# One kernel of convolution, attention and routed experts: GpSimd's queue is rearranged and the expert weights are copied by GpSimd

## Chip, cores and metric

The kernel runs on one core of a Trainium2 chip. The metric is the device time of one execution in microseconds (us), the median of several runs. The engines are TensorE (PE in the profile), VectorE (DVE), ScalarE (ACT), GpSimd (POOL) and SyncE (SP), which issues DMAs only. "Image i" counts from 0.

## What is computed

The input is 16 images of 192 channels by 32 x 32 pixels, float32. Three layers follow each other:

```
xn  = layernorm over the whole image(x) * g + b
Q,K,V = depthwise 3x3(grouped 1x1(xn))          # 8 heads of 24 channels
x   = W_f . (V softmax(K^T Q / alpha)) + b_f + xn
t   = tokens(x)                                  # 1024 tokens of 192
t  += proj(proj(causal_softmax(q k^T / sqrt(32)) v))   # 6 heads of 32, on layernorm(t)
s   = softmax(layernorm(t) . gate)               # 4 experts, the best 2 of each token
t  += sum over the two experts of weight * (gelu(t' W1 + b1) W2 + b2)   # 192 -> 768 -> 192
```

The output is t, back in the layout of the input.

## The kernel before

One program of 16 image stages and then one expert stage of 67 blocks. Five engines each have one instruction stream, written out by hand; semaphores tie them together. Each engine works strictly in the order of its stream, so an instruction that waits holds up all behind it.

**An image stage.** SyncE loads nine shifted copies of the padded image into `ring`; TensorE forms the convolution from them (`conv`), then the channel attention (`channel_products`, `attention_transpose`, `mixing`), and adds input and mixed values per chunk of 128 tokens, k = 0 to 7: `input_and_first_heads(i, k)` and `last_heads(i, k)`. VectorE takes each chunk out (`channel_mixed`) and gathers its statistics (`first_stats`). After four chunks GpSimd raises the variance to the power -1/2, `token_rstd(i, 0)` at L708, after eight `token_rstd(i, 1)`. VectorE normalizes (`normed`, L974), TensorE transposes (`norm_transposes`, L1690), and forms queries and keys (L1707) and values (L1715). Queries and keys are in fp32 split in a high and a low part; `load_keys` and `load_queries` restack them by DMA from `QKh` and `QKl` into `KS` and `QS` in three waves (tokens 0 to 255, 256 to 511, 512 to 1023) and two halves of the heads (j = 0 and 1). SyncE loads the keys of all waves and the queries of wave 2; GpSimd loads the queries of waves 0 and 1.

Then come 48 units (query chunk qc 0 to 7, head h 0 to 5). For each: TensorE scores (L1746), VectorE's maximum (L1004), ScalarE's exponential (L1445), TensorE's transposes (L1758), and the copy of up to 512 columns of them into `PT[h]`: by ScalarE (L1459) for the first four key chunks and by VectorE (L1017) for the others. The list `Passage` says who copies which piece. Per query chunk VectorE inverts the row sums, GpSimd spreads them (`inverse_wide`, L720 and L721), and TensorE transposes the result (`norms`, L1798), two units into the next chunk. `PT` lies over `QKh` and `QKl`, so who writes it first has to wait for the loads out of them (`stacks_loaded`).

While image i is in its first part, VectorE works out the routing of image i - 1 (`route`, seven steps); when the slots are known (L1161), GpSimd sends its 1024 normalized tokens to the experts' rows in DRAM: `send`, 16 indirect DMAs (L733) of 128 rows, two per chunk. In GpSimd's stream of an image stand, in this order: three chunks of sends, `token_rstd(i, 0)`, two, `token_rstd(i, 1)`, one, the six query loads of wave 0, two chunks of sends, the six of wave 1, two bias additions (L739), then `inverse_wide` of the eight chunks. SyncE issues in parallel.

**The expert stage.** Each of the 67 blocks is 512 rows of one expert, read from a table. `load_weights(r)` (SyncE, L578) copies the expert's first-layer weights, 128 x 3072 values or 1.5 MB, from `w_all` to `cur[r % 2]` by a DMA inside SBUF. A block has six steps j. Step n: TensorE's `up` (L1943, five products), ScalarE's two gelus (L1568, L1569), VectorE's low part `low_part` (L1332, g_lo = g - g_hi, semaphore `lo_sb`), TensorE's `down` (L1959 with g_hi, L1964 with g_lo). VectorE takes the answers out (`answer`), SyncE stores them. `UNIT_OF` names the blocks in which a unit of 512 output tokens is finished (blocks 9 and 10, 13 and 14, and so on): GpSimd fetches its rows by eight indirect DMAs (`fetch`, L799) two blocks earlier, after the copy of the biases (`copy_biases`, L785), and VectorE adds them (`combine`, from step 5 of the block before).

Of the kernel before, what the change touches and what calls it, by code (L numbers as in the profile page):

```python
# [19 lines left out]
def hybrid_block_kernel(nc, x, ln_g, ln_b, conv_w, conv_bias_row, conv_taps, conv_bias, alpha_rows, w_f_t, b_f,  # L20
# [50 lines left out]
    with ExitStack() as ctx:  # L71
# [188 lines left out]
        def sems(text):  # L260
# [28 lines left out]
        bcur_sb, xT_ps, xT_hi, xT_lo, up_ps, gelu_sb, lo_sb, down_ps, acc_ps, y_acc, yrow_sb = sems(  # L289
            "bcur_sb xT_ps xT_hi xT_lo up_ps gelu_sb lo_sb down_ps acc_ps y_acc yrow_sb")  # L290
        outT_ps, outs_sb, comb = sems("outT_ps outs_sb comb")
        xgt_ld = [sem(f"xgt_ld{n}") for n in range(3)]
        cur_ld = [sem(f"cur_ld{n}") for n in range(2)]
# [118 lines left out]
        class Passage:  # L412
            def __init__(self, with_image):
                self.pieces, self.of, self.stat = [], [[] for _ in SOFT], {}
                taken = {"act": 0, "dve": 0}
                for n, (qc, h) in enumerate(SOFT):
                    for k0 in range(0, qc + 1, TPC):
                        eng = "dve" if k0 else "act"
                        taken[eng] += 1
                        self.of[n].append(len(self.pieces))  # L420
                        self.pieces.append((eng, taken[eng], k0, min(TPC, qc + 1 - k0)))
                    if with_image and n in STAT_UNITS:
                        self.stat[STAT_UNITS.index(n)] = len(self.pieces)
                        self.pieces.append(("stat", STAT_UNITS.index(n), 0, 0))
# [68 lines left out]
        def _(sp):  # L493
# [32 lines left out]
            for i in range(B):  # L526
# [7 lines left out]
                for j in range(2):  # L534
                    load_keys(sp, 0, j, 0, QKh)
                    load_keys(sp, 0, j, 1, QKh)
                sp.wait_ge(qk_lo, NQ * i + PAIR_GROUPS)
                for j in range(2):
                    load_keys(sp, 0, j, 2, QKl)
                for j in range(2):  # L540
# [33 lines left out]
            def load_weights(r):  # L574
                expert = sp.value_load(tab[0:1, r:r + 1], min_val=0, max_val=E - 1)
                if r >= 2:
                    sp.wait_ge(up_ps, J * (r - 1))
                sp.dma_start(cur[r % 2][:, :].bitcast(F32), w_all[:, bass.ds(expert, 1), 0:4 * W1L].rearrange("p e f -> p (e f)").bitcast(F32)  # L578
                             ).then_inc(cur_ld[r % 2], 16)

# [30 lines left out]
            sp.wait_ge(w_split, 1)  # L611
            sp.wait_ge(table_sb, 1)
            load_weights(0)
# [3 lines left out]
            for r in range(NBLK):  # L617
                if r + 1 < NBLK:
                    load_weights(r + 1)
# [22 lines left out]
        def _(pool):  # L642
# [99 lines left out]
            for i in range(B):  # L742
                unpad_image(pool, i)
                if i:
                    send(i - 1, 0, 3)
                token_rstd(i, 0)
                if i:
                    send(i - 1, 3, 5)
                token_rstd(i, 1)
                if i:  # L750
                    send(i - 1, 5, 6)
                pool.wait_ge(qk_hi, NQ * i + PAIR_GROUPS)
                for j in range(2):
                    load_queries(g, 0, j, 0, QKh)
                    load_queries(g, 0, j, 2, QKh)
                pool.wait_ge(qk_lo, NQ * i + PAIR_GROUPS)
                for j in range(2):
                    load_queries(g, 0, j, 1, QKl)
                if i:
                    send(i - 1, 6, NC)  # L760
# [20 lines left out]
            def copy_biases(r):  # L781
                expert = pool.value_load(tab[0:1, r:r + 1], min_val=0, max_val=E - 1)
# [5 lines left out]
            def fetch(u):  # L788
# [7 lines left out]
                for kk in range(TPC):  # L796
# [6 lines left out]
            copy_biases(0)  # L803
            for r in range(NBLK):
                if r + 1 < NBLK:
                    copy_biases(r + 1)
                if r + 2 in UNIT_OF:
                    fetch(UNIT_OF[r + 2])
            for u in range(len(UNITS)):
                if finish_block(u) >= NBLK + 2:  # L810
                    fetch(u)
# [3 lines left out]
        def _(dve):  # L815
# [190 lines left out]
            def blocks_out(i, n):  # L1006

                qc, h = SOFT[n]
                for t in passage(i).of[n]:
                    eng, count, k0, nb = passage(i).pieces[t]  # L1010
                    if eng == "dve":
# [3 lines left out]
                        if n == H * TPC:  # L1015
                            stacks_loaded(dve, i, 2)
# [568 lines left out]
        def _(pe):  # L1585
# [237 lines left out]
            for i in range(B):  # L1823
# [25 lines left out]
                for k in range(4):  # L1849
                    last_heads(i, k)  # L1850
                input_and_first_heads(i, 5)
                for k in range(4, 6):
# [79 lines left out]
            def up(n):  # L1932
# [3 lines left out]
                if j == 0:  # L1936
                    pe.wait_ge(cur_ld[r % 2], 16 * (r // 2 + 1))
# [111 lines left out]
```

## Time and profile before

| | before |
|---|---|
| median of 3 runs | 3473.9 us (3473.06 to 3475.16) |
| profiled execution, its own time | 3473.06 us |
| its span | 3471.1 us |
| TensorE busy | 3123.2 us (90%) |
| VectorE busy | 2233.4 us (64%) |
| ScalarE busy | 1877.9 us (54%) |
| GpSimd busy | 893.4 us (26%) |

A span runs from the profile's first instruction to its last. The busy time of TensorE is the union of pipelined instructions whose ends are modelled, so busy is not the same as at its peak. The image stages end near 2350 us, the expert blocks run from 2399 to 3427 us. "PEclk" is the granted clock of TensorE, 1.00 for 2.4 GHz and 0.50 for 1.2 GHz. In brackets behind a row of a timeline stands the idle time of the engine before the instruction, and what ended it; "issue" is time for which the profile shows no releaser.

### The profile page before, as it was taken

How to read it: one execution, taken by the hardware profiler on the slowest of the kernel's cores; microseconds unless marked ns; L12 is line 12 of the kernel's file. 1: busy time of each engine (PE TensorE's matmuls, PEld its weight loads, DVE VectorE, ACT ScalarE, POOL GpSimd, SP SyncE). 2: the span in 40 equal slices, each digit the busy share in tenths (PEclk: the TensorE clock that was granted, in tenths of full speed). 3: DMA queues.
4: the chain of work that ended last, by engine and by line, in shares of the span. 5: the costliest groups of instructions: out<-in, count | busy, mean ns of one | idle time of the engine just before them, and what ended most of it. 6: DMA issues, size and time to landing. Idle time of an engine off the chain costs nothing. (4 is left out here: it accounts for less than half of the span.)

```text
span 3471.1 us, 72484 instructions
## 1 busy us (share of the span) xinstructions
PE 3123.2 (90%) x26642; PEld 2375.7 (68%) x26642; DVE 2233.4 (64%) x5739; ACT 1877.9 (54%) x3996; POOL 893.4 (26%) x1214
## 2 busy tenths in 40 slices
PE   4998898998988989889898898984999999999995
PEld 1666666666665666656666566663888888888885
DVE  3776677667776777767766677673555555555654
ACT  0646466464563654736647456462555555555553
POOL 2131303313123032230331313302032232323223
PEclk9999999999999999999999999986999999999997
DMA  7545345453454444643545445423576766767664
GB/s 178 140 122 148 110 118 135 128 138 106 123 153 120 127 114 115 170 118 108 137 121 149 110 122 142 120 74 111 174 214 207 224 214 206 222 205 219 213 205 128
DMA packets 250372, 519.82 MB, mean 150 GB/s; under 512 B 70919, under 2 KB 152775, under 8 KB 240377
## 3 DMA queue, kind: packets, MB, share of 16 engines
q1 hardware_dynamic: 212126, 444.13, 45.4%
q0 software_dynamic: 33792, 69.25, 6.9%
q8 instruction: 217, 3.56, 0.4%
q10 hardware_dynamic: 4107, 1.81, 0.3%
q14 instruction: 130, 1.06, 0.1%
HBM read 242.82 MB, written 117.71 MB: 104 GB/s over the span
## 5 line engine op out<-in xcount | busy, mean ns | idle before, releaser
L1004 DVE TENSOR_REDUCE minus_max<-ps 128x1 f32<-128x128 f32 (+7 forms) x768 | 572.0, 750 | 343.6 <-PE ps L1748 323.7
L1445 ACT ACTIVATE p_sb<-ps,minus_max 128x128 f32<-128x128 f32 (+7 forms) x768 | 569.2, 741 | 56.5 <-DVE minus_max L1004 51.2
L1758 PE MATMUL ps<-ident,p_sb 128*128 128x128 f32 x3456 | 551.7, 286 | 41.7 <-ACT p_sb L1445 14.7
L1332 DVE TENSOR_TENSOR g_lo<-g,g_hi 128x512 fp32r<-128x512 f32 x402 | 282.6, 703 | 369.6 <-ACT g_hi L1569 369.6
L1568 ACT ACTIVATE g<-ps,bcur 128x512 f32<-128x512 f32 x402 | 277.0, 689 | 428.3 <-PE ps L1943 427.2
L1459 ACT ACTIVATE PT<-ps 128x512 f32<-128x512 f32 (+3 forms) x768 | 396.9, 517 | 162.7 <-PE ps L1758 153.3
L1758 PEld LDWEIGHTS ps<-ident,p_sb 128*128 128x128 f32 x3456 | 383.5, 146 | 96.4 <-ACT p_sb L1445 32.1
L1746 PE MATMUL ps<-KS,QS 96*128 96x512 f32 (+3 forms) x1152 | 410.4, 415 | 29.0 <-ACT p_sb L1445 25.7
L1959 PE MATMUL ps<-w_all,g_hi 128*128 x1608 | 434.4, 351 | 0.2 <-issue 0.2
L1623 PE MATMUL ps<-ring,wconv 125*32 125x512 f32 (+1 forms) x3072 | 357.7, 606 | 16.6 <-DMA ring<-padded_scratch 16.6
L733 POOL DMA_INDIRECT routed_rows<-xhat,slot x256 | 253.6, 991 | 374.9 <-issue 374.9
L799 POOL DMA_INDIRECT got<-expert_rows,slot x256 | 258.2, 1009 | 326.7 <-issue 265.7
L720 POOL COPY inverse_wide<-inverse_sums 128x192 f32<-128x192 f32 x128 | 44.7, 349 | 1111.1 <-DVE inverse_sums L1025 1111.1
L1964 PE MATMUL ps<-w_all,g_lo 128*128 x1608 | 292.8, 263 | 0.0
L1964 PEld LDWEIGHTS ps<-w_all,g_lo 128*128 128x128 f32 x1608 | 289.0, 188 | 2.2 <-DVE g_lo L1332 0.3
L1959 PEld LDWEIGHTS ps<-w_all,g_hi 128*128 128x128 f32 x1608 | 263.4, 190 | 23.1 <-issue 0.5
L1569 ACT ACTIVATE g_hi<-ps,bcur 128x512 fp32r<-128x512 f32 x402 | 273.8, 681 | 0.0
L1943 PE MATMUL ps<-X_hi,cur 128*128 128x512 f32 x804 | 264.8, 410 | 7.8 <-ACT g_hi L1569 5.7
L1746 PEld LDWEIGHTS ps<-KS,QS 96*128 96x128 f32 x1152 | 206.5, 203 | 82.3 <-ACT p_sb L1445 47.8
L1943 PE MATMUL ps<-X,cur 128*128 128x512 f32 x804 | 249.4, 391 | 0.0
L1623 PEld LDWEIGHTS ps<-ring,wconv 125*32 125x32 f32 (+1 forms) x3072 | 92.1, 111 | 209.8 <-issue 195.7
L1017 DVE COPY PT<-ps 128x128 f32<-128x128 f32 (+3 forms) x384 | 184.9, 481 | 68.1 <-PE ps L1758 68.1
(278 smaller groups left out, 5531.7 us busy)
## 6 DMA issues: line engine op xcount, KB each, us to landing
ring<-padded_scratch SPq DMA_DIRECT2D x576, 204.0 KB
cur<-w_all SPq DMA_DIRECT2D x67, 1536.0 KB, 7.2
routed_rows<-zero_rows SPq DMA_DIRECT2D x67, 384.0 KB, 5.0
xgt<-routed_rows SPq DMA_DIRECT2D x67, 384.0 KB, 4.3
expert_rows<-y_rows SPq DMA_DIRECT2D x67, 384.0 KB, 3.0
padded_scratch<-xpad SPq DMA_DIRECT2D x32, 435.0 KB, 3.4
x_sb<-x SPq DMA_DIRECT2D x16, 768.0 KB
KS<-QKh SPq DMA_DIRECT2D x128, 96.0 KB, 2.3
```

The source lines that it names most:

```text
L1004: v.tensor_reduce(nmx[:, qc, h:h + 1], score_place(n), AX, ALU.max, negate=True).then_inc(mx_sb, 1)
L1332: v.tensor_tensor(g_lo[:, n % 2, :], g32[:, n % 2, :], g_hi[:, n % 2, :].bitcast(F32), ALU.subtract).then_inc(lo_sb, 1)
L1445: a.activation(p_sb[n % NP][:, 0:P * (qc + 1)], score_place(n), ACT.Exp, bias=nmx[:, qc, h:h + 1], accum_out=ls[:, qc, h:h + 1]).then_inc( ...
L1459: a.activation(PT[h][:, k0:k0 + nb, :], bank(pass_bank(t))[:, 0:P * nb].rearrange("p (k q) -> p k q", q=P), ACT.Copy).then_inc(PT_act, 1)
L1568: a.activation(g32[:, n % 2, :], bank(n % 2), ACT.Gelu, bias=b1)
L1569: a.activation(g_hi[:, n % 2, :], bank(n % 2), ACT.Gelu, bias=b1).then_inc(gelu_sb, 1)
L1623: last = t.matmul(bank(2 * (r % 2) + nh)[W * j:W * (j + 1), :], wconv[s][0:KROWS[s], h, c0:c0 + W], rhs, start=s == 0, stop=s == 1, skip_g ...
L1746: t.matmul(o[:, k0:k0 + keys], QS[0:96, qc // TPC, h, P * (qc % TPC):P * (qc % TPC + 1)], KS[0:96, h, k0:k0 + keys], start=True, stop=k0 + ...
L1758: last = t.transpose(bank(pass_bank(piece))[:, P * k:P * (k + 1)], p_sb[n % NP][:, P * (k0 + k):P * (k0 + k + 1)], ident[:, :])
L1943: last = t.matmul(bank(n % 2), w[:, W1L * part + P * j:W1L * part + P * (j + 1)], act_part[:, :], start=m == 0, stop=m == 4)
L1959: t.matmul(bank(acc_bank(r, tt))[:, 0:2 * C], g_hi[:, n % 2, P * tt:P * (tt + 1)], w2j, start=j == 0, stop=False, skip_group_check=True)
L1964: last = t.matmul(bank(acc_bank(r, tt))[:, 0:C], g_lo[:, n % 2, P * tt:P * (tt + 1)], w2j[:, 0:C], start=False, stop=j == J - 1, skip_grou ...
```

## The change

Five edits:

- The expert weights are copied by GpSimd: eight `tensor_copy` of 128 x 384 per block, two after each of the first four low parts of the block before. TensorE waits for `cur_sb` in place of `cur_ld`; SyncE's `load_weights` is gone. The eight gathers of a unit are spread: chunks 0 and 1 at the end of the block two before the one that finishes it, chunk 2 and chunk 3 between the copies of the block before.
- GpSimd's sends in an image: chunks 0 to 4 ahead of `token_rstd(i, 0)`, 5 and 6 ahead of `token_rstd(i, 1)`, 7 behind it; none behind the query loads.
- The three wave-0 query loads of j = 0 go from GpSimd to SyncE.
- The PT copies of heads 1 and 4 in query chunks 0 to 3 go from ScalarE to VectorE.
- TensorE issues `input_and_first_heads(i, 5)` after `last_heads` of chunks 0 and 1 and not after chunks 0 to 3.

```diff
-        cur_ld = [sem(f"cur_ld{n}") for n in range(2)]
...
-                        eng = "dve" if k0 else "act"
+                        eng = "dve" if k0 or (not wide_unit(n) and h % 3 == 1) else "act"
...
@@ sync
                     load_keys(sp, 0, j, 1, QKh)
+                load_queries(sp, 0, 0, 0, QKh)
+                load_queries(sp, 0, 0, 2, QKh)
                 sp.wait_ge(qk_lo, NQ * i + PAIR_GROUPS)
                 for j in range(2):
                     load_keys(sp, 0, j, 2, QKl)
+                load_queries(sp, 0, 0, 1, QKl)
...
-            def load_weights(r):
-                expert = sp.value_load(tab[0:1, r:r + 1], min_val=0, max_val=E - 1)
-                if r >= 2:
-                    sp.wait_ge(up_ps, J * (r - 1))
-                sp.dma_start(cur[r % 2][:, :].bitcast(F32), w_all[:, bass.ds(expert, 1), 0:4 * W1L].rearrange("p e f -> p (e f)").bitcast(F32)
-                             ).then_inc(cur_ld[r % 2], 16)
...
@@ gpsimd
                 if i:
-                    send(i - 1, 0, 3)
+                    send(i - 1, 0, 5)
                 token_rstd(i, 0)
                 if i:
-                    send(i - 1, 3, 5)
+                    send(i - 1, 5, 7)
                 token_rstd(i, 1)
                 if i:
-                    send(i - 1, 5, 6)
+                    send(i - 1, 7, NC)
                 pool.wait_ge(qk_hi, NQ * i + PAIR_GROUPS)
-                for j in range(2):
-                    load_queries(g, 0, j, 0, QKh)
-                    load_queries(g, 0, j, 2, QKh)
+                load_queries(g, 0, 1, 0, QKh)
+                load_queries(g, 0, 1, 2, QKh)
                 pool.wait_ge(qk_lo, NQ * i + PAIR_GROUPS)
-                for j in range(2):
-                    load_queries(g, 0, j, 1, QKl)
-                if i:
-                    send(i - 1, 6, NC)
+                load_queries(g, 0, 1, 1, QKl)
...
+            def copy_weights(r, expert, parts):
+                for n in parts:
+                    part = slice(W1L // 2 * n, W1L // 2 * (n + 1))
+                    g.tensor_copy(cur[r % 2][:, part], w_all[:, bass.ds(expert, 1), part].rearrange("p e f -> p (e f)")
+                                  ).then_inc(cur_sb, 1)
...
-            def fetch(u):
+            def fetch(u, chunks):
...
-            copy_biases(0)
-            for r in range(NBLK):
-                if r + 1 < NBLK:
-                    copy_biases(r + 1)
-                if r + 2 in UNIT_OF:
-                    fetch(UNIT_OF[r + 2])
+            expert = pool.value_load(tab[0:1, 0:1], min_val=0, max_val=E - 1)
+            copy_weights(0, expert, range(8))
+            copy_biases(0, expert)
+            for r in range(NBLK - 1):
+                expert = pool.value_load(tab[0:1, r + 1:r + 2], min_val=0, max_val=E - 1)
+                pool.wait_ge(lo_sb, J * r + 1)
+                copy_weights(r + 1, expert, (0, 1))
+                if r + 1 in UNIT_OF:
+                    fetch(UNIT_OF[r + 1], (2,))
+                pool.wait_ge(lo_sb, J * r + 2)
+                copy_weights(r + 1, expert, (2, 3))
+                copy_biases(r + 1, expert)
+                if r + 1 in UNIT_OF:
+                    fetch(UNIT_OF[r + 1], (3,))
+                pool.wait_ge(lo_sb, J * r + 3)
+                copy_weights(r + 1, expert, (4, 5))
+                pool.wait_ge(lo_sb, J * r + 4)
+                copy_weights(r + 1, expert, (6, 7))
                 if r + 2 in UNIT_OF:
-                    fetch(UNIT_OF[r + 2])
+                    fetch(UNIT_OF[r + 2], (0, 1))
...
@@ vector
-                        if n == H * TPC:
-                            stacks_loaded(dve, i, 2)
+                        if n in (1, 2 * H + 1, H * TPC):
+                            stacks_loaded(dve, i, (1, 2 * H + 1, H * TPC).index(n))
...
@@ tensor
-                for k in range(4):
-                    last_heads(i, k)
+                last_heads(i, 0)
+                last_heads(i, 1)
                 input_and_first_heads(i, 5)
-                for k in range(4, 6):
+                for k in range(2, 6):
                     last_heads(i, k)
...
                 if j == 0:
-                    pe.wait_ge(cur_ld[r % 2], 16 * (r // 2 + 1))
+                    pe.wait_ge(cur_sb, 8 * (r + 1))
```

## Rows read from the trace of the kernel before

**Rows 1.** Windows by stage: length, busy of each engine, PEclk, DMA share, GB/s.

```profile
245.00:2350.00 2105.00, 1906.18 (x18923) 1340.15 (x18923) 1473.69 (x3977) 1178.70 (x2787) 543.80 (x783) 0.96 0.47 126
2600.00:2900.00 300.00, 297.77 (x1751) 265.52 (x1752) 175.48 (x392) 175.86 (x293) 83.07 (x94) 1.00 0.71 215
```

**Rows 2.** Waits of TensorE in the image stages: total us, times, longest.

```profile
PE ps L1798 <- POOL inverse_wide L721: 81.3, 21, 6.5
```

**Rows 3.** Timeline of GpSimd in image 7: start us, duration us.

```profile
1085.79 1.10 POOL L733 DMA_INDIRECT routed_rows<-xhat,slot  x1 [16.88 <-issue]
...
1092.28 0.96 POOL L733 DMA_INDIRECT routed_rows<-xhat,slot  x1 [0.30 <-issue]
1095.51 1.04 POOL L708 TENSOR_TENSOR rstd<-rstd,minus_half 128x4 f32<-128x4 f32 x1 [2.27 <-DVE rstd L965]
...
1099.75 0.96 POOL L733 DMA_INDIRECT routed_rows<-xhat,slot  x1 [1.96 <-issue]
...
1121.46 3.63 POOL L739 TENSOR_TENSOR t_sb<-t_sb,bproj_bc 128x784 f32<-128x784 f32 x2
...
1125.33 0.23 POOL L721 COPY inverse_wide<-inverse_sums 128x64 f32<-128x64 f32 x1
```

**Rows 4.** Timeline of TensorE in image 7, where it waits.

```profile
1098.19 0.98 PE L1690 MATMUL ps<-ident,xhat 128*128 128x128 f32 x7 [0.60 <-DVE xhat L974]
...
1125.61 0.69 PE L1798 MATMUL ps<-ident,inverse_wide 128*128 128x128 f32 x2 [4.94 <-POOL inverse_wide L721]
```

**Rows 5.** Windows, first score to third norm transpose: images 0, 1, 15.

```profile
123.57:137.10 13.53, 11.28 (x102) 7.60 (x100) 9.46 (x27) 11.21 (x46) 3.60 (x6) 1.00 1.05 239
258.55:279.33 20.78, 14.97 (x103) 10.18 (x101) 9.92 (x28) 11.20 (x46) 8.91 (x13) 0.75 0.90 228
...
2243.96:2263.56 19.60, 14.26 (x103) 9.56 (x101) 7.69 (x23) 11.01 (x46) 9.47 (x14) 0.74 0.97 261
```

**Rows 6.** The chain that ended last, in the last 16 sends.

```profile
2371.18 4.16 issue
```

**Rows 7.** The costliest groups: the PT copies of ScalarE and of VectorE.

```profile
L1459 ACT ACTIVATE PT<-ps 128x512 f32<-128x512 f32 (+3 forms) x768 | 396.9, 517 | 162.7 <-PE ps L1758 153.3
...
L1017 DVE COPY PT<-ps 128x128 f32<-128x128 f32 (+3 forms) x384 | 184.9, 481 | 68.1 <-PE ps L1758 68.1
```

**Rows 8.** Window of query chunk 3 in image 8, norm transpose to norm transpose.

```profile
1284.50:1293.70 9.20, 8.39 (x99) 6.32 (x95) 7.88 (x15) 8.12 (x20) 0.53 (x2) 1.00 0.01 3
```

**Rows 9.** Timeline of SyncE in image 7: four key loads.

```profile
1105.18 2.56 SPq L346 DMA_DIRECT2D KS<-QKh  x4
```

**Rows 10.** Groups of GpSimd: busy us, mean ns.

```profile
L720 POOL COPY inverse_wide<-inverse_sums 128x192 f32<-128x192 f32 x128 | 44.7, 349 | 1111.1 <-DVE inverse_sums L1025 1111.1
...
L310 POOL COPY xn<-xpad 96x1024 f32<-96x1024 f32 x32 | 32.3, 1037 | 0.1
```

**Rows 11.** Timelines: first g_lo of blocks 8 and 9, first up of 9 and 10.

```profile
2523.29 0.68 DVE L1332 TENSOR_TENSOR g_lo<-g,g_hi 128x512 fp32r<-128x512 f32 x1
...
2535.43 0.65 PE L1943 MATMUL ps<-X_hi,cur 128*128 128x512 f32 x2
...
2538.42 0.68 DVE L1332 TENSOR_TENSOR g_lo<-g,g_hi 128x512 fp32r<-128x512 f32 x1
...
2551.38 0.65 PE L1943 MATMUL ps<-X_hi,cur 128*128 128x512 f32 x2
```

**Rows 12.** Timeline of GpSimd: a unit's eighth gather mid-stage, and at the end.

```profile
2530.06 0.95 POOL L799 DMA_INDIRECT got<-expert_rows,slot  x1 [7.87 <-issue]
...
3447.02 0.94 POOL L799 DMA_INDIRECT got<-expert_rows,slot  x1 [2.26 <-issue]
```

**Rows 13.** Timeline in block 10: a GpSimd copy beside g_lo, and its reader.

```profile
2556.73 0.35 POOL L785 COPY bcur<-wb_all 128x198 f32 x1 [8.30 <-DVE y_rows L1356]
2556.79 0.83 DVE L1332 TENSOR_TENSOR g_lo<-g,g_hi 128x512 fp32r<-128x512 f32 x1 [0.23 <-ACT g_hi L1569]
...
2558.40 0.36 PE L1964 MATMUL ps<-w_all,g_lo 128*128 x2
```

More of the change, by code:

```diff
@@ L287, in hybrid_block_kernel @@
         SENT = 16 * 2 * NC
-        bcur_sb, xT_ps, xT_hi, xT_lo, up_ps, gelu_sb, lo_sb, down_ps, acc_ps, y_acc, yrow_sb = sems(
-            "bcur_sb xT_ps xT_hi xT_lo up_ps gelu_sb lo_sb down_ps acc_ps y_acc yrow_sb")
+        cur_sb, bcur_sb, xT_ps, xT_hi, xT_lo, up_ps, gelu_sb, lo_sb, down_ps, acc_ps, y_acc, yrow_sb = sems(
+            "cur_sb bcur_sb xT_ps xT_hi xT_lo up_ps gelu_sb lo_sb down_ps acc_ps y_acc yrow_sb")
         outT_ps, outs_sb, comb = sems("outT_ps outs_sb comb")
         xgt_ld = [sem(f"xgt_ld{n}") for n in range(3)]
-        cur_ld = [sem(f"cur_ld{n}") for n in range(2)]
         yrow_st = [sem(f"yrow_st{n}") for n in range(2)]
@@ L610, in _ @@
             sp.wait_ge(t_st, 16 * B)
-            sp.wait_ge(w_split, 1)
-            sp.wait_ge(table_sb, 1)
-            load_weights(0)
             sp.wait_ge(sent, SENT * B)
@@ L617, in _ @@
             for r in range(NBLK):
-                if r + 1 < NBLK:
-                    load_weights(r + 1)
                 if r + 1 in UNIT_OF:
@@ L779, in _, with copy_biases @@
             pool.wait_ge(table_sb, 1)
-            def copy_biases(r):
-                expert = pool.value_load(tab[0:1, r:r + 1], min_val=0, max_val=E - 1)
+            def copy_weights(r, expert, parts):
[3 more added lines that the diff above has]
+                                  ).then_inc(cur_sb, 1)
+            def copy_biases(r, expert):
                 if r >= 2:
@@ L795, in fetch @@
                     pool.wait_ge(comb, 2 * TPC * (u - 1))
-                for kk in range(TPC):
+                for kk in chunks:
                     for a in range(2):
@@ L801, in fetch @@
                                              ).then_inc(got_ld[u % 2], 16)
-            copy_biases(0)
-            for r in range(NBLK):
-                if r + 1 < NBLK:
-                    copy_biases(r + 1)
+            expert = pool.value_load(tab[0:1, 0:1], min_val=0, max_val=E - 1)
[16 more added lines that the diff above has]
+                copy_weights(r + 1, expert, (6, 7))
                 if r + 2 in UNIT_OF:
-                    fetch(UNIT_OF[r + 2])
+                    fetch(UNIT_OF[r + 2], (0, 1))
+            assert not {NBLK, NBLK + 1} & set(UNIT_OF)
             for u in range(len(UNITS)):
                 if finish_block(u) >= NBLK + 2:
-                    fetch(u)
+                    fetch(u, range(TPC))
         @block.vector
```

## Prediction

> **What bounds the kernel now.** I read the profile in the order of its stages. The busy share by stretch comes first [rows 1]: through the images TensorE is busy 1906 of 2105 us, and through the expert blocks 297.8 of 300. So the expert stage is TensorE's own pace, and an edit there can only lose time, while the image stage has some 200 us of idle TensorE. The list of waits says who owns it [rows 2]: 81.3 us go to the transposes at L1798, which wait for `inverse_wide` from GpSimd, some 5.2 us in each of the 15 images that have rows to send (the rest of the 21 are short). The timeline of GpSimd in image 7 shows why [rows 3], and TensorE's beside it what it costs [rows 4]: 16 indirect sends of the image before, 12 query loads and two bias additions stand in one queue, `inverse_wide` ends at 1125.6, and TensorE idles 4.94 us before it. The same queue also serves `token_rstd(i, 0)`: it starts at 1095.51, after GpSimd itself had waited 2.27 us for VectorE, so it isn't late, and TensorE waits only 0.60 us at L1690 for what hangs on it.
>
> Windows from an image's first score to the third norm transpose (the one of chunk 1) give the whole price [rows 5]. Image 0 has nothing to send: 13.53 us at full clock. Images 1 and 15 take 20.78 and 19.60 at mean clocks of 0.75 and 0.74: their stall is followed by a stretch at the lower level, 1.2 GHz. Such a window costs (20.78 + 19.60)/2 - 13.53 = 6.7 us more than image 0's, some 5 of it the wait and the rest the clock; over the fifteen images the mean is a little lower, and I take 6.5.
>
> **The change, part by part.**
>
> *The wait at L1798 goes.* Behind `token_rstd(i, 1)` GpSimd loses three query loads and two sends, and two more move ahead of it. In [rows 3] the sends' pitch is (1092.28 - 1085.79)/5 = 1.3 us, so four sends less behind the first query loads are 5.2 us, and three loads at GpSimd's own issue are more than 1. The wait was 5.2. That is enough: -6.5 x 15 = -98 us. The lower bound of the gain is zero, if what comes below delays GpSimd by as much; it doesn't, since TensorE is delayed with it.
>
> *A wait at L1690 comes.* `send(i-1, 0, 5)` puts ten sends ahead of `token_rstd(i, 0)` where six were. What releases the first send (the slots, at 1085) doesn't move. The sixth send ends at 1093.24; four more at 1.3 us end at 1098.3. But the eighth send of an image isn't issued at that pitch: at 1099.75 GpSimd has idled 1.96 us instead of 0.30. In the last burst of 16 this happens too, 4.16 us before the eighth [rows 6]. With 1.7 us for it the tenth ends at 1100.0, and `token_rstd(i, 0)` starts 4.45 us later than 1095.51. Queued behind it in GpSimd: the sends 5 to 7 and the second rstd, which then is on time; waiting for it: VectorE's `normed(i, 0)`, and then TensorE's norm transposes, which have nothing to do in between. So TensorE idles 0.60 + 4.45 = 5.05 us there: +4.45 x 15 = +67 us. Bounds: 2.8 a time without the long wait (+42), 4.7 with it at 2 us (+70).
>
> *The clock.* Five us of idle is what preceded the low stretches of [rows 5], so I expect one after the new wait also. There the work is dense (the matrix products of queries, keys and values), where the scores of small chunks hid part of the loss. In [rows 5] image 1 ran at 0.75 for 20.78 us, that is 10.4 us at the lower level, image 15 10.2, part of it in the wait. Seven us of dense work at half speed lose 3.5, less what the conversions of T hide in the first few us: I take 2.5, +37 us; bounds 0 and 3.5 (+52).
>
> *PT copies from ScalarE to VectorE.* Eight of 48 per image go over (heads 1 and 4 of chunks 0 to 3), 517 and 481 ns each by the two engines' means [rows 7]. In chunk 3's window [rows 8] ScalarE is busy 8.12, TensorE 8.39 and VectorE 7.88 of 9.20. Two full copies on VectorE (about 0.7 each, estimated from the mean of smaller ones) make it 9.3, so that chunk doesn't gain and may lose; the three smaller chunks may gain up to TensorE's idle, 0.8 each at most. Sum -0.3 an image, -5 us; bounds -25 and +24 (VectorE sets the pace of chunk 3, 1.5 a time).
>
> *Query loads of wave 0, j = 0, to SyncE.* Three issues of 2.56/4 = 0.64 us [rows 9] stand between the key loads; the wave-1 keys behind them slip by 1.9 us. The values of tokens, which TensorE works through before the first score, cover it: 0, and +1 us an image if that cover were gone. *last_heads reordered*: chunks 2 and 3 reach VectorE somewhat later; their statistics feed the same `token_rstd(i, 0)`, which now waits for sends: 0.
>
> *Expert weights by eight GpSimd copies in place of a DMA.* A copy of 384 columns lies between 349 ns at 192 and 1037 at 1024 [rows 10]: 0.51. Eight are 4.1 us a block. They must be done when TensorE starts the next block: from the first g_lo's end (2523.97) to that start (2535.43) are 11.46 us, and in the block after 12.28 [rows 11]. A plain block is safe. In the block before a finished unit GpSimd also has the bias copy (0.35) and four gathers (4 x 1.3 = 5.2). One gather in eight waits long: 7.87 us in the middle, 2.26 at the end, where no weights are in flight [rows 12]. The weights leave the queues, so I take 2.26, 2.0 more than usual: 4.1 + 0.35 + 5.2 + 2.0 = 11.6, 0.2 late. Then come four gathers of the second unit (5.2), the next block's copies start 11.6 + 5.2 - 15.1 = 1.7 late, and end at 13.3 against 12.28: 1.0 late, less where the long wait falls elsewhere. About 1 us for each of 15 pairs of units, +15 us; bounds 0 and +50. SyncE's queue, without the weight loads, only gets shorter. The first block's copies (4.1 us) lie under the X transposes, and the 4.16 us of [rows 6], with a weight load in flight, become 2: -2 us.
>
> The copies also meet VectorE. Beside a bias copy of 0.35 us g_lo took 0.83 us against 0.68 [rows 11, 13]; TensorE used it at 2558.40, 0.78 us after its end. Two copies in a row would have to hold it for that long before TensorE waits: 0. The Trainium skill, "SBUF — State Buffer", section "Who interferes with whom", says that a VectorE instruction with two SBUF inputs is shut out for the whole of a GpSimd instruction that reads SBUF if that one came first. That speaks against this change: by it g_lo would have been shut out nearly 0.3 us, where the row shows 0.15, and a copy of 0.51 us would hold it for up to that, still below the 0.78; two in a row would make it a wait (the fifth rival).
>
> **Sum** on the profiled execution's span of 3471.1: -98 + 67 + 37 - 5 + 15 - 2 = +14, so 3485. That execution's own time was 3473.06, 2 us above its span and 0.8 below the median of 3473.9: +14 on the median is 3488, which I predict.
>
> **Rivals.** *The clock stays up after the new wait.* For it: no stall at L1690 was ever this long, so nothing here shows its consequence. Against: every stall at L1798 of this size had one. -37: 3451; it decides once the wait stays short enough, wherever that is. *The eighth send isn't late*, since the three loads fewer shift what it waits for: delay 2.8 (67 becomes 42) and perhaps half the clock's loss: 3445; against: it is the same send in every image, and in a plain burst. *Sends don't hold up rstd at all* (a slot ready earlier): -98 - 5 + 15 - 2: 3384; nothing speaks for it. *The long gather wait isn't the weights'*: with 4 us instead of 2.3 in each of 30 units, +50: 3538. *Two copies in a row shut VectorE out*: 0.3 us in two steps of 67 blocks, +40: 3528. *VectorE sets chunk 3's pace*: +29 against my term: 3517. *The change only swaps one wait for another at the same price*: that is my forecast's lower part.
>
> **How the numbers follow.** My forecast, a swap of waits that ends slightly worse, 0.46 (own range 3465 to 3512). Clock stays up 0.12, eighth send in time 0.10, no delay at all 0.05, long gather waits 0.12, copies against VectorE 0.06, VectorE's pace 0.09. The bound of what can be told from no change is 0.2%, 7 us: 3467 to 3481. Faster: 0.12 + 0.10 + 0.05 and a fifth of my case, 0.09: 0.36. Same: 0.13. Slower: 0.51. Range 3440 to 3535: it leaves out the full gain and the far end of the gathers.
>
> **What would show it.** In the profile after: L1798's wait for GpSimd below 10 us in all; L1690's wait for xhat near 5 us in 15 images, 75 in sum; the tenth send's end near 15 us after the slots; a clock of about 0.75 in the 13 us behind the norm transposes; first score to third norm transpose near 13.5 us; TensorE waiting at L1943's successor for GpSimd's copies in every fourth block or two, 1 us at most; gathers' long waits near 2.3. The forecast is wrong if rstd isn't late (then faster by 2 to 3%), or if blocks start late for want of weights (then slower by more than 1.5%).

## The result, and the profile after

| | before | after |
|---|---|---|
| median | 3474.5 us (3473.06 to 3482.41, 4 runs) | 3536.25 us (3533.25 to 3541.68, 4 runs) |
| span of the profiled execution | 3471.1 us | 3529.7 us |
| last norm transpose of image 15 | 2342.8 us | 2365.6 us |
| first to last `up` product of the expert blocks | 1029.1 us | 1066.6 us |

The ratio is 1.0175, interval 1.0154 to 1.0195: slower, 1.25 us beyond the range's end. Of the 58.6 us that the span grew, 22.8 come in the image stages (forecast about 1), 37.5 in the expert stage (forecast 15), and 2.2 are won on the way from the one to the other (forecast 2).

The waits of TensorE in the changed kernel, image stages first (total us, times, longest). They answer to [rows 2]:

```profile
PE ps L1696 <- DVE xhat L980: 85.0, 16, 6.3
PE ps L1752 <- ACT p_sb L1451: 40.5, 89, 9.1
...
PE ps L1804 <- POOL inverse_wide L711: 15.4, 26, 0.9
PE ps L1752 <- DMA QS<-QKl: 14.6, 16, 1.5
...
PE ps L1949 <- issue: 38.9, 23, 2.1
```

The first row is the new wait at the norm transposes, and the third is what is left of the old one, in pieces of at most 0.9 us. The fourth and the last weren't there before: the first score of an image waits for a query load, and blocks of the expert stage start late. (L1696, L1752, L1804 and L1949 were L1690, L1746, L1798 and L1943.)

GpSimd in image 7, and TensorE behind it. It answers to [rows 3, 4]:

```profile
1090.22 1.10 POOL L723 DMA_INDIRECT routed_rows<-xhat,slot  x1 [17.10 <-issue]
...
1101.02 0.96 POOL L723 DMA_INDIRECT routed_rows<-xhat,slot  x1 [1.95 <-issue]
1102.29 0.96 POOL L723 DMA_INDIRECT routed_rows<-xhat,slot  x1 [0.31 <-issue]
1103.55 0.96 POOL L723 DMA_INDIRECT routed_rows<-xhat,slot  x1 [0.30 <-issue]
1104.54 1.05 POOL L698 TENSOR_TENSOR rstd<-rstd,minus_half 128x4 f32<-128x4 f32 x1
```

```profile
1107.21 0.47 PE L1696 MATMUL ps<-ident,xhat 128*128 128x128 f32 x1 [5.38 <-DVE xhat L980]
...
1125.46 0.30 PE L1752 MATMUL ps<-KS,QS 96*128 96x128 f32 x1 [0.43 <-DMA QS<-QKl]
...
1131.59 0.44 PE L1804 MATMUL ps<-ident,inverse_wide 128*128 128x128 f32 x2 [0.22 <-POOL inverse_wide L711]
```

The tenth send ends 14.3 us behind the start of the first, the eighth is the one that waits 1.95 us, and `token_rstd(i, 0)` follows without a gap.

Windows of the changed kernel (length, busy times, PEclk, DMA share, GB/s): first score to third norm transpose in images 1 and 15, query chunk 3 of image 8, and the first 6.8 us behind the new wait. The first two answer to [rows 5], the third to [rows 8]:

```profile
269.05:282.12 13.07, 11.03 (x100) 7.62 (x100) 10.33 (x31) 9.77 (x40) 1.05 (x4) 1.00 0.88 196
2267.13:2281.63 14.50, 13.52 (x100) 9.26 (x100) 9.00 (x28) 9.96 (x40) 1.04 (x4) 0.76 0.93 212
1288.39:1298.09 9.70, 8.30 (x96) 6.29 (x95) 8.63 (x17) 7.57 (x18) 0.53 (x2) 1.00 0.01 2
...
1106.69:1113.49 6.80, 6.28 (x18) 4.62 (x19) 5.67 (x19) 1.79 (x3) 4.47 (x6) 0.51 0.17 58
```

GpSimd in blocks 8 and 9 of the expert stage, from the first low part of block 8 on, and the first product of the blocks behind them. It answers to [rows 11, 12]:

```profile
2541.61 0.95 POOL L770 CAST cur<-w_all 128x384 fp32r x2 [1.73 <-DVE g_lo L1338]
2542.75 0.97 POOL L790 DMA_INDIRECT got<-expert_rows,slot  x1 [0.20 <-issue]
2544.03 0.95 POOL L790 DMA_INDIRECT got<-expert_rows,slot  x1 [0.30 <-issue]
2544.98 0.96 POOL L770 CAST cur<-w_all 128x384 fp32r x2
2545.88 0.82 POOL L776 COPY bcur<-wb_all 128x198 f32 x1
2546.86 0.98 POOL L790 DMA_INDIRECT got<-expert_rows,slot  x1 [0.17 <-issue]
2551.08 0.95 POOL L790 DMA_INDIRECT got<-expert_rows,slot  x1 [3.24 <-DVE g_lo L1338]
2552.03 2.31 POOL L770 CAST cur<-w_all 128x384 fp32r x4
...
2558.30 0.95 POOL L790 DMA_INDIRECT got<-expert_rows,slot  x1 [0.30 <-DVE g_lo L1338]
2559.25 1.43 POOL L770 CAST cur<-w_all 128x384 fp32r x2
...
2569.32 2.31 POOL L770 CAST cur<-w_all 128x384 fp32r x4
```

```profile
2554.45 0.69 PE L1949 MATMUL ps<-X_hi,cur 128*128 128x512 f32 x2 [1.83 <-issue]
...
2571.74 0.70 PE L1949 MATMUL ps<-X_hi,cur 128*128 128x512 f32 x2 [1.69 <-issue]
```

The page shows no releaser for these two, but each starts 0.1 us behind the end of the eighth copy, and so do all 30 late blocks. Such a pair comes 15 times: the first is late by 0.3 to 1.9 us (mean 1.05), the second by 1.6 to 2.1 (mean 1.72), 41.6 us in sum.

### The profile page after: what moved, and what is told of

It reads as the page before. It is cut to its first block and busy times, and to the rows that moved or that the text cites. A ratio compares the mean times of both kernels' runs of the same rounds, so it can differ in the third digit from the quotient of the medians.

```text
span 3529.7 us, 73345 instructions
## 1 busy us (share of the span) xinstructions
PE 3125.3 (89%) x26642; PEld 2381.5 (67%) x26642; DVE 2337.5 (66%) x5867; ACT 1836.2 (52%) x3868; POOL 1145.8 (32%) x1702
## 3 DMA queue, kind: packets, MB, share of 16 engines
q14 instruction: 138, 1.13, 0.1%
## 5 line engine op out<-in xcount | busy, mean ns | idle before, releaser
L1764 PE MATMUL ps<-ident,p_sb 128*128 128x128 f32 x3456 | 542.6, 282 | 42.7 <-ACT p_sb L1451 17.8
L1338 DVE TENSOR_TENSOR g_lo<-g,g_hi 128x512 fp32r<-128x512 f32 x402 | 312.5, 777 | 327.6 <-ACT g_hi L1575 327.6
L1752 PE MATMUL ps<-KS,QS 96*128 96x512 f32 (+3 forms) x1152 | 404.2, 410 | 56.4 <-ACT p_sb L1451 40.5
L1764 PEld LDWEIGHTS ps<-ident,p_sb 128*128 128x128 f32 x3456 | 376.0, 143 | 96.3 <-issue 33.5
L1465 ACT ACTIVATE PT<-ps 128x512 f32<-128x512 f32 (+3 forms) x640 | 340.8, 532 | 159.7 <-PE ps L1764 151.7
L770 POOL CAST cur<-w_all 128x384 fp32r x536 | 281.2, 557 | 392.6 <-DVE g_lo L1338 392.3
L1949 PE MATMUL ps<-X_hi,cur 128*128 128x512 f32 x804 | 263.6, 409 | 43.1 <-issue 38.9
L1023 DVE COPY PT<-ps 128x512 f32<-128x512 f32 (+3 forms) x512 | 246.7, 482 | 71.7 <-PE ps L1764 71.0
L1752 PEld LDWEIGHTS ps<-KS,QS 96*128 96x128 f32 x1152 | 203.0, 200 | 108.7 <-ACT p_sb L1451 60.2
L1949 PE MATMUL ps<-X,cur 128*128 128x512 f32 x804 | 250.9, 394 | 0.0
```

What stands on the lines that cost most here:

```text
L770: g.tensor_copy(cur[r % 2][:, part], w_all[:, bass.ds(expert, 1), part].rearrange("p e f -> p (e f)")).then_inc(cur_sb, 1)
L1338: v.tensor_tensor(g_lo[:, n % 2, :], g32[:, n % 2, :], g_hi[:, n % 2, :].bitcast(F32), ALU.subtract).then_inc(lo_sb, 1)
L1465: a.activation(PT[h][:, k0:k0 + nb, :], bank(pass_bank(t))[:, 0:P * nb].rearrange("p (k q) -> p k q", q=P), ACT.Copy).then_inc(PT_act, 1)
L1752: t.matmul(o[:, k0:k0 + keys], QS[0:96, qc // TPC, h, P * (qc % TPC):P * (qc % TPC + 1)], KS[0:96, h, k0:k0 + keys], start=True, stop=k0 + ...
L1764: last = t.transpose(bank(pass_bank(piece))[:, P * k:P * (k + 1)], p_sb[n % NP][:, P * (k0 + k):P * (k0 + k + 1)], ident[:, :])
L1949: last = t.matmul(bank(n % 2), w[:, W1L * part + P * j:W1L * part + P * (j + 1)], act_part[:, :], start=m == 0, stop=m == 4)
```

## The experiments

All are compared with the kernel before in runs on the same chip (medians 3472.5 to 3477.0 us).

### One edit at a time

The order of the sends alone:

```diff
-                    send(i - 1, 0, 3)
+                    send(i - 1, 0, 5)
...
-                    send(i - 1, 3, 5)
+                    send(i - 1, 5, 7)
...
-                    send(i - 1, 5, 6)
+                    send(i - 1, 7, NC)
...
-                if i:
-                    send(i - 1, 6, NC)
```

> The kernel before with the new order of the sends alone (chunks 0 to 4, 5 and 6, 7, all ahead of the query loads, which all stay with GpSimd). The prediction's terms for it: -98 + 67 + 37 = +6 us. Theory A, from the two traces: image 0, which sends nothing, got 3.0 us longer in the changed kernel and the others 0.9, so the other edits cost some 3 us an image and the sends give back about 2: -30 us here. Rival B: the other edits cost images 1 to 15 less than image 0, and the swap of the waits is even: within 10 us of before. In both, TensorE waits about 5 us at the norm transposes in 15 images and not at the norms.

Measured: 3443.85 us, ratio 0.9921 (0.9904 to 0.9937), 30 us faster. The wait at the norm transposes is there (80.7 us, 16 times), the one at the norms isn't (11.8 us, longest 0.5). Per image of 1 to 14: 4.7 us lost ahead of the norm transposes, 0.6 between them and the first score, where part of the stretch runs at the low clock, and 7.4 won between the first score and the third norm transpose, which takes 12.7 us now.

The three query loads alone:

```diff
+                load_queries(sp, 0, 0, 0, QKh)
+                load_queries(sp, 0, 0, 2, QKh)
...
+                load_queries(sp, 0, 0, 1, QKl)
```

> The kernel before with the three wave-0 query loads of j = 0 issued by SyncE, nothing else. The prediction's term: 0. Theory A: TensorE waits for the last of them before the first score of an image as it did in image 0 of the changed kernel (1.5 us), so up to +24 us, less what GpSimd's shorter queue takes off the wait at the norms (three issues of about 1 us, so up to 3 us an image, -45): between -30 and +10 for the whole kernel, with image 0 slower by 1 to 1.7 us. Rival B: GpSimd's gain is all that shows: image 0 as before, -45 us.

Measured: 3419.25 us, ratio 0.9842 (0.9824 to 0.9861), 55 us faster, more than either theory gave. Image 0 waits 1.13 us at its first score; no later image does. The wait at the norms falls from 5.2 to 2.0 us:

```profile
PE ps L1799 <- POOL inverse_wide L724: 32.2, 21, 2.7
```

The period of images 1 to 14 falls by 3.4 us, of which 3.2 are the wait. So the edit that I costed at nothing was the best of the five by itself.

The PT copies alone (the line `eng = ...` and the waits for the loads), and the order of `last_heads` alone:

> The kernel before with the PT copies of heads 1 and 4 in query chunks 0 to 3 on VectorE, nothing else. The prediction's term: -5 us (bounds -25 and +24). Theory A, from image 0 of the changed kernel (first score to the norm transposes of chunk 3 longer by 2.2 us there): about 2 us an image, +30 us; where the wait at the norms hides some of it in the first chunk, +20. Rival B: the 2.2 us came of the late query load, and the copies are free: 0 to -5.

> The kernel before with the order of last_heads alone: input_and_first_heads(i, 5) after chunks 0 and 1. The prediction's term: 0, since it was covered by a late token_rstd(i, 0). Without that cover chunks 2 and 3 reach VectorE later by one group of products (about 1 us), and TensorE could wait that much at the norm transposes: 0 to +15 us. The rival: the order feeds VectorE more evenly, 0 to -10.

Measured: the copies 3495.84 us, ratio 1.0067 (1.0050 to 1.0083), 22 us slower. Chunk 2 takes 0.35 us longer and chunk 3 0.59, in every image but the last, 14 us together; most of the rest lies in chunks 0 and 1. The order of `last_heads` 3486.39 us, ratio 1.0034 (1.0021 to 1.0047), some 10 us slower: TensorE waits 1.31 us at the norm transposes in place of 0.61 (22.4 us in sum in the image stages), 0.7 more in each of 15 images.

The expert part alone:

> The kernel before with the expert part of the change alone: GpSimd's copies for the weights and the gathers spread. The prediction's term: +15 - 2 = +13 us. Theory A: the expert stage's +37.5 us and the -2 us of the way into it don't depend on the image stages: +35 us, image stages unchanged. Rival B: a part of it comes with the changed image stages: +13 to +25.

Measured: 3512.97 us, ratio 1.0119 (1.0099 to 1.0139), 39 us slower, with the waits at the block starts of the changed kernel (38.8 us under "issue") and the image stages as before.

### Edits together

The sends and the query loads; then all four edits of the image stages, with the weights still loaded by DMA:

> The kernel before with two edits together, the order of the sends and the three query loads on SyncE. Alone they brought -30 and -55 us. Theory A: both take away the same wait at the norms (4.7 us of it the one, 3.2 the other), and what stays when both are there is the send order's own price, 5 us at the norm transposes in each of 15 images with the clock behind it, plus a wait of about 0.5 us at the first score: -20 to -30 us, so 25 to 35 us worse than the query loads alone. Rival B: the two gains add: -85 us.

> The changed kernel with the weights still loaded by DMA and the gathers as before: its four edits in the image stages alone. Theory A, additive stages: the changed kernel's 3536 less the 39 of the expert part alone, 3497. By the edits one by one: the sends with the query loads 0, the PT copies +22, the order of last_heads +10 or, covered by the late token_rstd(i, 0), 0: 3496 to 3506. Rival B: the parts cover each other and less is left, 3474 to 3485.

Measured: 3476.33 us, ratio 0.9999 (0.9985 to 1.0012), and 3501.18 us, ratio 1.0083 (1.0068 to 1.0098). The two gains of 30 and 55 us don't add, they vanish: 32 us worse than the sends alone. Of these 18 are seen in the image stages of the profiled executions (the one with the two edits was the fastest of its 12, 11 us below the median), most of them as a wait (14.7 us in sum) that neither edit has alone in images 1 to 15. Part of it is paid twice. In images 1, 2, 7 and 10, which wait 1.0 to 1.3 us at the first score, a part of the stretch behind it runs at the low clock; in the others, which wait 0.5 to 1.0, it doesn't. Windows from first score to third norm transpose, images 7 and 8:

```profile
1111.33:1125.84 14.51, 13.45 (x101) 9.35 (x101) 9.43 (x27) 11.19 (x45) 1.04 (x4) 0.76 0.95 219
1253.56:1266.31 12.75, 11.21 (x100) 7.66 (x101) 9.42 (x27) 10.86 (x45) 1.04 (x4) 1.00 0.92 204
```

The four images lose 1.8 us each in this way. The changed kernel's windows of images 1 and 15 above differ in the same way (1.00 and 0.76). First scores of image 7 with the two edits, and with one thing more, below:

```profile
1111.33 0.30 PE L1745 MATMUL ps<-KS,QS 96*128 96x128 f32 x1 [1.22 <-DMA QS<-QKl]
```

```profile
1104.28 0.24 PE L1745 MATMUL ps<-KS,QS 96*128 96x128 f32 x1
```

The second is of this kernel, in which GpSimd adds its biases ahead of its six wave-1 loads:

```diff
+                for j in range(2):
+                    output_bias(i, j)
                 for j in range(2):
                     for r, part in enumerate((QKh, QKl, QKh)):
                         load_queries(g, 1, j, r, part)
-                for j in range(2):
-                    output_bias(i, j)
```

> The order of the sends and the query loads on SyncE together, and besides GpSimd's two bias additions (3.7 us) ahead of its six query loads of wave 1 in place of behind them. With the two edits alone an image's first score waits 0.9 us for SyncE's last load of wave 0, issued about 4 us ahead of it. Theory A: GpSimd's wave-1 loads, issued 9 to 5 us ahead of the first score once no sends stand between, fill the DMA queues before SyncE's wave-0 load; 3.7 us later they don't, the wait at the first score goes, and 10 to 20 us come back: 3456 to 3466. Rival B: SyncE issues that load too late whatever GpSimd does: the wait stays at 0.9 and the time at 3476.

Measured: 3455.20 us, ratio 0.9947 (0.9930 to 0.9964), 21 us below the two edits by the medians and 9 between the traces. The waits for `QS<-QKl` fall from 14.7 us (16 times) to 4.2 (5 times), and no image has the low clock behind its first score. In image 7 SyncE issues the load 4.0 us ahead of the first score and it lands after 2.2; with GpSimd's wave-1 loads ahead of it, it was issued 4.3 us ahead and took 4.2. So the loads that GpSimd could now issue early held up the one that was needed first.

### What makes the blocks late

All eight gathers behind the copies, and nothing else different from the expert part alone:

```diff
-                if r + 1 in UNIT_OF:
-                    fetch(UNIT_OF[r + 1], (2,))
...
-                    fetch(UNIT_OF[r + 2], (0, 1))
+                    fetch(UNIT_OF[r + 2], range(TPC))
```

> The expert part of the change alone, but with all eight gathers of a unit behind the copies of the block two before it, as in the kernel before; the copies stay as they are, two behind each of the first four low parts. Theory A: blocks start late because gathers, with their long wait of 2 to 3 us, stand ahead of the last copies in GpSimd's queue; then TensorE's waits at block starts (41.5 us in sum with the gathers between the copies) fall below 10 and the kernel takes 3470 to 3482. Rival B: what is late is the sum of GpSimd's work in the two blocks of a pair, wherever the gathers stand: the waits stay above 25 us and the time above 3495. Rival C: VectorE held by the copies makes the blocks late: the waits stay, and with them all of the +39.

Measured: 3533.99 us, ratio 1.0171 (1.0144 to 1.0198). My theory A fell: the waits at block starts stay (44.5 us), and some 9 us of waits for `g_lo` come on top:

```profile
PE ps L1946 <- issue: 41.1, 18, 3.5
...
PE ps L1967 <- DVE g_lo L1335: 9.4, 6, 1.6
...
PE ps L1946 <- ACT g_hi L1572: 3.3, 6, 0.8
```

GpSimd, from the end of the first unit's gathers to the end of the second's:

```profile
2522.14 0.96 POOL L791 DMA_INDIRECT got<-expert_rows,slot  x1 [5.74 <-issue]
2523.11 2.29 POOL L771 CAST cur<-w_all 128x384 fp32r x4
2525.35 0.34 POOL L777 COPY bcur<-wb_all 128x198 f32 x1
2525.66 2.58 POOL L771 CAST cur<-w_all 128x384 fp32r x4
2528.40 0.97 POOL L791 DMA_INDIRECT got<-expert_rows,slot  x1 [0.16 <-issue]
...
2541.27 0.95 POOL L791 DMA_INDIRECT got<-expert_rows,slot  x1 [4.38 <-issue]
```

From 2523.1 to 2542.2 GpSimd does one block's copies and eight gathers and never waits for another engine: 19.1 us, where a plain block takes 14.65. The sum is what is late, wherever the gathers stand. This run alone doesn't rule out that VectorE, held by the copies, is the cause (rival C); the next one does. In these rows the eighth gather waits 5.7 and 4.4 us with no weights in flight; over the 30 units of the pairs it is 2.2 to 5.7, 3.9 in the mean.

ScalarE takes four of the eight copies:

```diff
-                copy_weights(r + 1, expert, (0, 1))
+                copy_weights(r + 1, expert, (0,))
...
+                if j < 4 and r + 1 < NBLK:
+                    part = slice(W1L // 2 * (4 + j), W1L // 2 * (5 + j))
+                    a.activation(cur[(r + 1) % 2][:, part],
+                                 w_all[:, bass.ds(expert, 1), part].rearrange("p e f -> p (e f)"),
+                                 ACT.Copy).then_inc(cur_act, 1)
```

> The expert part of the change alone, but from the second block on GpSimd makes only four of a block's eight weight copies, one behind each of the first four low parts, and ScalarE the other four, one behind each of the first four pairs of gelus. GpSimd's queue of a block gets some 2.2 us shorter; it issues the gathers as in the change. Theory A: the blocks start late (41.5 us in sum) because copies, gathers and the long waits in the gathers add up to more than a block in GpSimd's queue; with 2.2 us less a block the first block of a pair is in time and the second at most 0.5 us late: waits below 10 us, the time 3470 to 3482. Rival B: VectorE's g_lo, held by a copy, makes them late; halving the copies halves it: waits near 20 us, 3490. Rival C: ScalarE, with four copies more, sets the pace of the steps: waits inside the blocks, 3490 or more.

Measured: 3477.51 us, ratio 1.0011 (0.9997 to 1.0024). Waits at block starts 8.8 us in place of 41.5:

```profile
PE ps L1959 <- issue: 4.4, 4, 2.0
PE ps L1959 <- ACT g_hi L1576: 4.2, 10, 0.8
```

The two rows hold nearly all of them. GpSimd's halved copies took off four fifths of the wait, more than the half that rival B gives, and ScalarE's part of what is left is 4.2 us. With the start of every late block 0.1 us behind the eighth copy this shows the length of GpSimd's queue as the cause.

### A faster version

The query loads on SyncE, and one of GpSimd's bias additions behind the first and one behind the second `inverse_wide`, with VectorE waiting for each as it needs it:

```diff
-                for j in range(2):
-                    output_bias(i, j)
                 for qc in range(NC):
                     inverse_wide(i, qc)
+                    if qc < 2:
+                        output_bias(i, qc)
...
-                if k == 0:
-                    dve.wait_ge(tb_sb, 2 * (i + 1))
+                if k % TPC == 0:
+                    dve.wait_ge(tb_sb, 2 * i + 1 + k // TPC)
```

> The query loads on SyncE, and besides the two bias additions of GpSimd (3.7 us) one behind the first and one behind the second spread inverse in place of ahead of them; VectorE waits for the second addition at chunk 4 only. The kernel with the query loads alone still waits 2.0 us at the norms and has 1.5 to 2 us of low clock behind it. Theory A: a queue of GpSimd that is late by 2.0 us is relieved of 3.7, the wait and the low clock go: -2.5 us an image more, 3380 us, and a clock of 1.00 in the chunk behind. Rival B: the additions only move the lateness to the next inverse or to VectorE's addition of chunk 0: within 10 us of the 3419 of the query loads alone.

> The query loads on SyncE and the bias additions behind the spread inverses (3372 us, about 100 below the kernel before), together with the shared weight copies. Theory A: image stages and expert stage add up: 3372 plus whatever the shared copies bring or cost against the kernel before, so 3368 to 3380. If the shared copies cost as much as the change's, 3410.

Measured: 3372.31 us, ratio 0.9705 (0.9682 to 0.9728), 3% faster than the kernel before and the best of all. With the shared copies added 3375.71 us, 0.9720 (0.9704 to 0.9736), no difference that can be told. Of the first: GpSimd's first spread inverse, now waiting for VectorE and not the other way round, and the window of image 1 from first score to third norm transpose, which was 20.78 us at a clock of 0.75:

```profile
1076.92 0.34 POOL L723 COPY inverse_wide<-inverse_sums 128x192 f32<-128x192 f32 x1 [1.65 <-DVE inverse_sums L1026]
1077.22 0.23 POOL L724 COPY inverse_wide<-inverse_sums 128x64 f32<-128x64 f32 x1
1077.41 1.85 POOL L742 TENSOR_TENSOR t_sb<-t_sb,bproj_bc 128x784 f32<-128x784 f32 x1
```

```profile
261.64:274.33 12.69, 11.16 (x103) 7.60 (x101) 9.42 (x27) 11.20 (x46) 5.92 (x12) 1.00 0.94 233
```

## Why the prediction was wrong in size

The sign was right; the sum was +14 and the span grew by 58.6. Three terms cost more than forecast: the query loads on SyncE by 32 us, the PT copies by 27 and the expert weights by 26. The old wait and the clock came out 13 and 28 us better, so errors of both signs brought the time as near to the range's end as it is.

| term | predicted | measured | by |
|---|---|---|---|
| wait at the norms goes, with its clock | -98 | -111 | sends alone, 7.4 x 15 |
| wait at the norm transposes | +67 | +70 | sends alone, 4.7 x 15 |
| clock behind it | +37 | +9 net | sends alone, 0.6 x 15 |
| query loads on SyncE | 0 | -55 alone, +32 beside the sends | medians |
| PT copies | -5 | +22 | median |
| last_heads | 0 | +10 alone; +3 is left for it beside the rest | medians |
| expert weights, with the first block | +13 | +39 | median |

*The old wait.* As predicted it went. The size was off because I measured the stall against image 0's 13.53 us; without any lateness in GpSimd the stretch takes 12.7.

*The new wait.* The step held in each part: the eighth send waits (1.95 us, 1.7 taken), the tenth ends 14.3 us behind the start of the first and 15.3 behind the slots (15 taken), TensorE waits 5.4 us (5.05 taken). The rivals "the eighth send isn't late" and "sends don't hold up rstd" fell.

*The clock.* It fell in all 15 images, as expected: 0.51 for 6.8 us in the window above, 0.51 to 0.74 over the same stretch of the others. From the first norm transpose to the first score the sends alone take 0.6 us longer than the kernel before, in place of 2.5. But 0.6 is a net number and not the price of the clock. In images 11 and 15 of the sends alone the wait is the same 5.1 us and the clock behind it isn't; the whole stretch of both, then 6.8 us from 0.5 us ahead of it:

```profile
1645.28:1661.68 16.40, 15.65 (x86) 12.78 (x87) 11.23 (x27) 8.06 (x17) 13.44 (x19) 0.91 0.56 154
2201.82:2219.55 17.73, 17.07 (x86) 13.80 (x87) 11.19 (x27) 8.06 (x17) 13.41 (x19) 0.82 0.50 142
1644.76:1651.56 6.80, 6.19 (x23) 4.72 (x24) 5.99 (x19) 2.39 (x4) 4.46 (x6) 0.75 0.18 60
2201.30:2208.10 6.80, 6.28 (x18) 4.62 (x19) 5.66 (x19) 1.79 (x3) 4.47 (x6) 0.50 0.17 58
```

A quarter of the clock over 6.8 us, 1.7 us of work at full speed, cost 1.3 us. In the kernel before this stretch runs at full clock and takes 16.7 us, 1.8 of it short waits of TensorE, five of the six for VectorE; in the sends alone 0.7 us of waits are left. So a part of what the clock takes was idle before, which is one reason why the net is small. No image had a wait of 5 us with the full clock behind it, so the whole price isn't measured. The rival "clock stays up" had the wrong mechanism and nearly the right net price.

*Query loads: the step that failed first.* I asked only whether SyncE's keys slip and costed the three loads taken from GpSimd at nothing of their own, since I held the old wait to be gone by the sends. By themselves they take 3.2 us from it. Beside the sends there is nothing left for them to gain, and their own wait shows: my "+1 us an image if that cover were gone" was what happened, but the cover wasn't SyncE's keys; it was that GpSimd's sends used to stand between its loads of wave 0 and of wave 1.

*PT copies.* Chunk 3 was said to lose up to 1.5 us and chunks 0 to 2 to gain; chunk 3 loses 0.59 and none gains. In its window after, VectorE is busy 8.63 of 9.70 us, TensorE 8.30, ScalarE 7.57: less work for ScalarE (8.12 before) bought nothing, as it wasn't what the others waited for. TensorE's waits for the exponential rise, to 35.1 us with the copies alone and 40.5 in the changed kernel, from 25.7. That the maxima stand behind the copies in VectorE's stream and so delay the exponentials is my reading; no run changes it alone. The rival "VectorE sets chunk 3's pace" had the right direction and its +29 was near.

*Expert weights: the mis-sized term, +15 against 41.6 us of waits.* For the first block of a pair I had 11.6 us of queue against 11.46. In block 8 it took 12.7: the copies 4.2, the bias copy 0.8 (0.35 taken), the gathers and their gaps 7.7 (7.2 taken, the long wait 3.24 in place of 2.26). And the deadline moved: block 9 wanted its weights 11.18 us behind the first low part, 0.3 sooner than I counted. Block 8 is one of the worst; in the mean of the 15 pairs the last copy ends 12.1 us behind that low part and is wanted at 11.15. For the second block the queue was nearly right, 13.5 us (13.3 taken), but the deadline is 11.88 in the mean, not 12.28. I then took "about 1 us for each of 15 pairs" where my own two blocks gave 0.2 + 1.0; the runs show 1.05 + 1.72. The faster plain blocks give 0.46 us back in 8 blocks: 41.6 - 3.7 = 37.9, and the stage grew by 37.5. The rival "the long gather wait isn't the weights'" was half right: the kernel with all gathers behind the copies shows 2.2 to 5.7 us with no weights in flight. In the changed kernel, with eight copies a block between them, they are 2.2 to 3.3; with four copies a block on GpSimd and the gathers in the same places they are 3.8 to 5.5 in the first unit of each pair. So neither the weight DMA nor the place of the gathers sets this wait by itself, and what it waits for stays open.

*Copies against VectorE.* They held each other longer than I wrote. Two low parts of the changed kernel, each beside copies of the timeline of blocks 8 and 9 above:

```profile
2545.06 1.42 DVE L1338 TENSOR_TENSOR g_lo<-g,g_hi 128x512 fp32r<-128x512 f32 x1 [1.59 <-ACT g_hi L1575]
...
2569.55 1.73 DVE L1338 TENSOR_TENSOR g_lo<-g,g_hi 128x512 fp32r<-128x512 f32 x1 [1.33 <-ACT g_hi L1575]
```

They took 1.42 and 1.73 us where an undisturbed one takes 0.69. The first copy of each pair had started 0.1 and 0.2 us earlier. The Trainium skill, "SBUF — State Buffer", section "Who interferes with whom", says that whoever issues first keeps the shared pair for its whole instruction; here the trace agrees: g_lo took 0.7 and 1.0 us longer, where one copy takes 0.51 and two in a row 0.95. In the mean g_lo grew from 703 to 777 ns. But TensorE hardly waits for it (0.2 us in the expert part alone), so the rival of two copies in a row has the right effect and no price.

The first three terms make -32, where the medians gave -30. The sum of the measured parts is -30 + 32 + 22 + 3 + 39 = +66, where the medians differ by 62. The 32 and the 3 are differences of medians that the sum then adds up again, so it tests only that the image part (+27) and the expert part (+39) add. The median of the kernel before itself moved by 4.5 us from round to round, so +3 can't be told from 0. The image part was forecast at about +1 with errors of both signs inside it.

## What to carry to other kernels

When several edits relieve the same wait, cost each alone as well as together: the second one brings nothing but its own price, and the best single edit can lie among those costed at nothing. For a queue that is late by 2 us look first for what can stand behind the late instruction (here a bias addition that nobody wanted yet) before moving other work ahead of someone else's deadline. When copies go to an engine that also gathers, add up its whole queue over the worst two blocks against the deadline of the kernel after the change, which can come sooner than before.

## What the hardware showed beyond that

- Behind equal waits of 5.1 us, 6.8 us at a clock of 0.50 cost 1.3 us more than 6.8 us at 0.75. Against the kernel before at full clock the stretch grew by 0.6 us in the mean, while TensorE's own short waits in it fell from 1.8 to 0.7 us. The old stall and the stretch behind it cost 7.4 us for a wait of 5.2.
- In the kernel with the sends and the query loads, a wait of 1.0 to 1.3 us at the first score was followed by the low clock in four images (14.5 us from there to the third norm transpose); in those with 0.5 to 1.0 us it wasn't (12.7 us).
- The eighth of a run of indirect DMAs waits: for sends mostly 1.95 us (up to 2.9 in the changed kernel, 4.16 in the last image of the kernel before), for gathers 4.0 to 8.1 in the kernel before with the weights in flight, 2.2 to 3.3 in the changed kernel, 2.2 to 5.7 with all eight in a row.
- With the 1.5 MB weight DMA gone, plain blocks 1 to 7 ran in 14.65 us and not 15.11; behind block 8 plain blocks take 15.07 to 15.1 in both. The whole difference lies at one place: the first product of a block's second step starts 2.70 to 2.78 us into blocks 1 to 7 before and 2.30 us after, and the profile gives 0.24 to 0.32 us of it as a wait for ScalarE's `g_hi`. In blocks 10 and 11 of the changed kernel it starts at 2.79 and 2.74 again. Why it does wasn't settled.
- A load issued 4.3 us ahead of its use landed 0.1 us ahead of it behind another queue's loads, and 1.8 us ahead of it, issued 4.0 us ahead, without them.
